# Order of front, router and first blocks in a vision layer with routed experts, with matmuls that nobody reads

### Which function is being tuned?

```python
h = _L0_tok_ref(x, W0, b0, W1, b1, W2, b2, Wf, bf, idx0, idx1, idx2)
h = jnp.concatenate([broadcast cls_tok, h], axis=1)              # 8 x 257 x 192
h = h + _L0_attn_ref(_layernorm(h), A_real, A_imag, B, C, log_delta)   # irfft(rfft(u) * rfft(K))
h = h + _L0_ffn_ref(_layernorm(h), w_fc, w_proj, w_gate)
# _L0_ffn_ref
router_logits = x @ w_gate                       # 8 experts, top 2, renormalised
h = gelu(x @ wf[expert])                         # 192 -> 768
o = sum over the two experts of p * (h @ wp[expert])   # 768 -> 192
```

### What was edited?

ScalarE makes the envelopes of the convolution's kernel ahead of the copies of level 1, and the raw rows of level 0 sooner; TensorE turns level 1 behind the matmuls of level 2, and takes some pieces of the bound and the first half of level 0 at other places; the second half of level 0 no longer waits for the transformed kernel or for the scale. The last tile's logits are taken ahead of the strips of the fourth pair, in other banks. The conversions of units have other places: units 3 and 4 behind the logits of the third pair, units 5 to 7 behind the router, 8 to 10 behind the first block's gates, and the rest one at a time, two in a block. `beside(n)` issues n matmuls of 128x128x128 into a bank that nobody reads before it is written again.

```diff
-READY_UNITS = 9
-UNIT_SLOTS = {i: (7 + 2 * i, 8 + 2 * i) for i in range(1, 7)} | {7: (21, 22, 23)}
+READY_UNITS = 11
+def units_beside(i):
+    first = READY_UNITS + 2 * i
+    return [n for n in (first, first + 1) if n < UNITS]
...
 # ScalarE, front
-            level12_patches()
-            xsines(0)
-            xsines(1)
-            xsines(2)
-            xsines(3)
-            level12()
+            level1_patches()
+            for k in range(4):
+                xsines(k)
+            level2()
             xenvelopes()
+            level1()
+            by_image(0)
             level12_fused()
-            by_image(0)
+            khat_inputs()
             turned(0, 0, B)
             fused(0)
-            khat_inputs()
+            khat_copies()
             by_image(1)
...
 # ScalarE, router and blocks
+            second_norm(3)
             strips(2)
-            second_norm(3)
             x_turned(3)
+            act.wait_ge(xt_ps, B // 2 + 1)
+            nc.scalar.activation(xt_last[:, 0], ps[:, 2, 0:B], ACT.Copy)
+            nc.scalar.activation(xt_last[0:D2, 1], ps[0:D2, 3, 0:B], ACT.Copy).then_inc(xt_sb, 1)
+            x_high(B // 2)
             strips(3)
-            high_parts(6, 7)
-            x_high(B // 2)
-            act.wait_ge(xt_ps, B // 2 + 1)
-            nc.scalar.activation(xt_last[:, 0], ps[:, 6, 0:B], ACT.Copy)
-            nc.scalar.activation(xt_last[0:D2, 1], ps[0:D2, 7, 0:B], ACT.Copy).then_inc(xt_sb, 1)
-            high_parts(8)
+            high_parts(*range(6, 9))
...
+            high_parts(9, 10)
...                                      # in gelu(i): behind the gelu, and behind the copy of hh
+                high_parts(*units_beside(i)[0:1])
...
+                high_parts(*units_beside(i)[1:2])
...
 # VectorE, router
             mean_times_root(2, n2, norm_ready)
-            low_parts(3, 4)
             n3 = second_stats(3)
             pair_logits(1)
             mean_times_root(3, n3, norm_ready)
             last_positions()
             pair_logits(2)
-            low_parts(5)
+            low_parts(3, 4)
...
+            own.sync()
+            dve.wait_ge(last_logit_ps, 1)
+            own.inc(v.tensor_copy(lg[0:B, 2 * B], ps[0:B, 2, P:P + NE]))
             pair_logits(3)
-            own.sync()
-            dve.wait_ge(logit_ps, B // 2 + 1)
-            own.inc(v.tensor_copy(lg[0:B, 2 * B], ps[0:B, 7, 0:NE]))
...
 # VectorE, blocks
-            low_parts(6, 7, 8)
+            low_parts(5, 6, 7)
             turned(0, 0)
             gates(0)
+            low_parts(8, 9, 10)
             turned(1, 1)
             gates(1)
             hidden(0)
+            low_parts(*units_beside(0)[0:1])
             for i in range(1, NBLK):
-                low_parts(*UNIT_SLOTS.get(i, ()))
                 if i + 1 < NBLK:
                     turned(i + 1, (i + 1) % 2)
                     gates(i + 1)
+                low_parts(*units_beside(i - 1)[1:2])
                 output(i - 1)
+                low_parts(*units_beside(i)[0:1])
                 hidden(i)
...
 # TensorE
+            def beside(n):
+                for _ in range(n):
+                    mm(ps[:, 1, 0:P], lhsT=ones16[:, :], rhs=ltri16[:, :], start=True, stop=True)
...
             pe.wait_ge(h_sb, 4)
             turn_level0(1)
+            fused(1)
             pe.wait_ge(khat_ready, 1)
-            pe.wait_ge(scale_ready, 1)
-            fused(1)
...
             logit_strips(2)
+            pe.wait_ge(h2_ready, B)
+            beside(18)
+            turn_x(3)
+            ...                              # the last tile's transposes, into banks 2 and 3
             logits_back(2)
-            turn_x(3)
+            beside(10)
             logit_strips(3)
+            ...                              # the last tile's logits
             logits_back(3)
...
+            pe.wait_ge(vec_own, marks["blocks"])
+            beside(40)
             for k in range(2 * TILES):
                 ...                          # the slots of the blocks
             ins.then_inc(slot_ps, 1)
+            beside(60)
```

More of the change, by code:

```diff
@@ L436, in vit_layer @@
         xt_ps, xt_sb, logit_ps = sem("xt_ps"), sem("xt_sb"), sem("logit_ps")
+        last_logit_ps = sem("last_logit_ps")
         strip_ps, strip_sb, lg_ready = sem("strip_ps"), sem("strip_sb"), sem("lg_ready")
@@ L475, in vit_layer @@
         block = ctx.enter_context(nc.Block())
+        marks = {}
         @block.sync
@@ L672, in xturns, with level1_patches @@
                 ins.then_inc(xturn_ready, 1)
-            def level12_patches():
+            def level1_patches():
                 act.wait_ge(raw1_in, 16 * 8)
@@ L678, in level12_patches, with level2 @@
                                      ACT.Copy).then_inc(byb1_ready, 1)
-                act.wait_ge(t1_ps, 1)
-                nc.scalar.activation(t1.rearrange("p b s -> p (b s)"), pf[0:96, 2048:3072], ACT.Copy).then_inc(t1_sb, 1)
-            def level12():
+            def level2():
                 act.wait_ge(tokw_in, 16 * TOKEN_LOADS)
@@ L688, in level12, with level1 @@
                                      ACT.Identity, bias=tb[:, 1:2]).then_inc(y2_sb, 1)
+                act.wait_ge(t1_ps, 1)
+                nc.scalar.activation(t1.rearrange("p b s -> p (b s)"), pf[0:96, 2048:3072], ACT.Copy).then_inc(t1_sb, 1)
+            def level1():
                 act.wait_ge(y1_ps, 1)
@@ L722, in khat_inputs, with khat_copies @@
                                      ACT.Copy).then_inc(kt_ready, 1)
+            def khat_copies():
                 act.wait_ge(khat_ps, 1)
@@ L732, in fused @@
                     ins = nc.scalar.activation(h[:, half, 2 * c:2 * c + 2, :].rearrange("p b d -> p (b d)"),
-                                               ps[:, 4 * half + c, 0:2 * D], ACT.Copy)
+                                               ps[:, c, 0:2 * D], ACT.Copy)
                     ins.then_inc(h_sb if half else h_copied, 1)
@@ L855, in gelu @@
                                      ACT.Gelu_apprx_tanh, scale=fc_back).then_inc(hs_ready, 1)
+                high_parts(*units_beside(i)[0:1])
                 act.wait_ge(ht_ps, i + 1)
                 nc.scalar.activation(hh[:, par].rearrange("p (k n) -> p k n", k=2), ps[:, 2:4, 0:H // 2], ACT.Copy, scale=h_scale).then_inc(hh_ready, 1)
+                high_parts(*units_beside(i)[1:2])
             for i in range(NBLK):
-                high_parts(*UNIT_SLOTS.get(i, ()))
                 gelu(i, i % 2)
@@ L974, in root @@
                 return n
-            dve.wait_ge(zs_ps, 1)
-            v.tensor_copy(z_shared[ROW0:P, :], ps[ROW0:P, 6, 0:D]).then_inc(zs_sb, 1)
             part_done(0)
@@ L982, in _ @@
             part_done(3)
+            dve.wait_ge(zs_ps, 1)
+            v.tensor_copy(z_shared[ROW0:P, :], ps[ROW0:P, 6, 0:D]).then_inc(zs_sb, 1)
             dve.wait_ge(zs_sb, 1)
@@ L1010, in _ @@
             own.inc(v.tensor_copy(ident16[:, :], ident))
+            own.inc(v.tensor_copy(ltri16[:, :], C["ltri"]))
+            own.inc(v.memset(ones16[:, :], 1.0))
+            own.inc(v.memset(ohb16[:, TILES], 0.0))
             def first_stats(c):
@@ L1165, in _ @@
             own.inc(v.tensor_copy(ids16, C["ids"]))
-            own.inc(v.tensor_copy(ltri16[:, :], C["ltri"]))
-            own.inc(v.memset(ones16[:, :], 1.0))
-            own.inc(v.memset(ohb16[:, TILES], 0.0))
+            own.sync()
+            dve.wait_ge(last_logit_ps, 1)
+            own.inc(v.tensor_copy(lg[0:B, 2 * B], ps[0:B, 2, P:P + NE]))
             pair_logits(3)
-            own.sync()
-            dve.wait_ge(logit_ps, B // 2 + 1)
-            own.inc(v.tensor_copy(lg[0:B, 2 * B], ps[0:B, 7, 0:NE]))
             dve.wait_ge(lg_ready, B // 2)
@@ L1224, in _ @@
             own.link(v.tensor_copy(slt_f[:, :], slt_i[:, :, :].rearrange("p k j -> p (k j)")))
+            marks["blocks"] = own.n
             own.link(v.tensor_tensor(ohb, bc(iota16[:, 0:NBLK], 1, 2 * TILES), bc(blk_f[:, :], 2, NBLK), ALU.is_equal))
@@ L1323, in _ @@
                 bounds(n)
[L1324 to L1328, removed]
             pe.wait_ge(tokw_in, 16 * TOKEN_LOADS)
@@ L1335, in _ @@
             ins.then_inc(y2_ps, 1)
+            pe.wait_ge(byb1_ready, 1)
+            for b in range(B):
+                k = 2048 + b * P
+                ins = nc.tensor.transpose(pf[0:96, k:k + P], byb1[:, b].rearrange("p g c -> p (g c)"), ident)
+            ins.then_inc(t1_ps, 1)
             for n in range(4, 7):
@@ L1365, in _ @@
             ins.then_inc(z_ps, 1)
-            turn_level0(0)
-            for n in range(10, 14):
-                bounds(n)
             pe.wait_ge(ytab_ready, 1)
             pe.wait_ge(xtab_ready, 4)
-            pe.wait_ge(t0_sb, 1)
             pe.wait_ge(zs_sb, 1)
@@ L1387, in fused @@
                         at = P * half
-                        ins = mm(ps[:, 4 * half + c, m * D:(m + 1) * D], lhsT=tok[:, 2 * c + m, at:at + P],
```

(28 more changed lines are left out.)

### Where does the old version spend its time?

One profiled execution on the slowest core, in us unless ns is written; L12 is line 12 of the kernel. 1 busy time (PEld: TensorE's weight loads), 2 busy tenths in 40 slices (PEclk: granted clock), 3 DMA queues, 4 the chain that ended last, 5 costly groups with the idle time before them and its releaser, 6 DMA issues.

```text
span 355.7 us, 7094 instructions
## 1 busy us (share of the span) xinstructions
PE 272.1 (76%) x2334; PEld 205.9 (58%) x2334; DVE 232.5 (65%) x535; ACT 171.8 (48%) x269; POOL 188.2 (53%) x151
## 2 busy tenths in 40 slices
PE   0523983978999997312278988999999999999960
PEld 0412943856555654112156766878887888788840
DVE  4999977245799987699649896445544554455430
ACT  5957676325450387510057784444444444444430
POOL 3888788760201333500607765667665766666431
PEclk9975585999999999555599999999999999999996
DMA  4993190830605223756447512333242333231300
GB/s 127 309 292 134 19 348 12 276 100 2 155 1 157 68 87 90 217 179 191 110 149 200 138 26 36 48 51 50 32 56 45 47 41 53 41 50 18 32 2 0
DMA packets 22815, 35.46 MB, mean 100 GB/s; under 512 B 5350, under 2 KB 16092, under 8 KB 22782
## 3 DMA queue, kind: packets, MB, share of 16 engines
q1 hardware_dynamic: 13406, 26.77, 24.5%
q0 software_dynamic: 9088, 7.65, 14.3%
q10 hardware_dynamic: 288, 0.59, 0.5%
HBM read 29.40 MB, written 7.16 MB: 103 GB/s over the span
## 4 chain that ended last, share of the span: by engine, by line
PE 64%; DVE 17%; ACT 9%; DMA 5%; issue 3%; POOL 0%; POOLq 0%; DVEq 0%; SPq 0%
PE ps L1559 18%; PE ps L1574 10%; PE ps L1582 7%; PE ps L1481 6%; PE ps L1569 5%; PE ps L1440 4%; ACT wroom L659 2%; DMA stage<-w_proj 2%; DVE wroom L1056 2%; PE ps L1333 2%; PE ps L1551 2%; ACT wroom L670 2%; PE ps L1350 2%; PE ps L1318 1%; DVE sroom L1231 1%
## 5 line engine op out<-in xcount | busy, mean ns | idle before, releaser
L621 POOL DMA_INDIRECT out<-sroom,idx x40 | 63.4, 1586 | 55.8 <-DVE sroom L1272 33.9
L1559 PE MATMUL ps<-wroom,sroom 128*128 x400 | 72.9, 330 | 5.8 <-DVE sroom L1257 3.4
L1279 DVE SCALAR_TENSOR_TENSOR sroom<-ps,wsc,sroom 128x768 f16<-128x768 f32 x40 | 40.7, 1018 | 41.6 <-ACT sroom L857 41.6
L612 POOL DMA_INDIRECT sroom<-x_rows,idx x40 | 46.5, 1163 | 34.4 <-DVE idx L1248 22.5
L857 ACT ACTIVATE sroom<-ps,wsc 128x768 f16<-128x768 f32 x40 | 36.0, 900 | 54.5 <-PE ps L1582 54.5
L854 ACT ACTIVATE sroom<-ps,wsc 128x768 f32<-128x768 f32 x40 | 35.9, 898 | 48.8 <-PE ps L1559 48.8
L1559 PEld LDWEIGHTS ps<-wroom,sroom 128*128 128x128 f16 x400 | 38.5, 99 | 29.9 <-issue 9.3
L581 POOL DMA_INDIRECT sroom<-px,id_sb x32 | 43.2, 1349 | 9.8 <-issue 9.8
L1574 PE MATMUL ps<-wroom,sroom 128*128 x480 | 46.5, 247 | 0.2 <-DVE sroom L1279 0.2
L1574 PEld LDWEIGHTS ps<-wroom,sroom 128*128 128x128 f16 x480 | 37.5, 98 | 3.1 <-issue 0.5
L588 POOL TENSOR_TENSOR rstd<-veps,mhalf 128x2 f32<-128x2 f32 (+3 forms) x11 | 9.7, 882 | 51.2 <-DVE veps L972 51.0
(11 more groups left out here) (272 smaller groups left out, 451.2 us busy)
## 6 DMA issues: line engine op xcount, KB each, us to landing
stage<-w_fc SPq DMA_DIRECT2D x5, 512.0 KB, 5.4
stage<-w_proj SPq DMA_DIRECT2D x5, 512.0 KB, 5.9
stage<-w_proj SPq DMA_DIRECT2D x4, 576.0 KB, 4.9
uroom<-w_fc SPq DMA_DIRECT2D x4, 512.0 KB, 8.5
uroom<-w_proj SPq DMA_DIRECT2D x4, 512.0 KB, 4.4
x_rows<-sroom SPq DMA_DIRECT2D x2, 800.0 KB
sroom<-w_fc SPq DMA_DIRECT2D x4, 384.0 KB, 3.3
sroom<-w_fc SPq DMA_DIRECT2D x8, 192.0 KB, 4.4
```

Of the source, the lines that this page charges most:

```text
L612: nc.gpsimd.indirect_dma_start(xs[:, r, :], None, x_rows, bass.IndirectOffsetOnAxis(ap=idx[:, i:i + 1].bitcast(U32), axis=0), bounds_check ...
L621: nc.gpsimd.indirect_dma_start(out_rows, bass.IndirectOffsetOnAxis(ap=idx[:, i:i + 1].bitcast(U32), axis=0), o_sb[:, i % O_RING, :], None, ...
L1279: v.scalar_tensor_tensor(out=hl[:, par].rearrange("p (k n) -> p k n", k=2), in0=ps[:, 2:4, 0:H // 2], scalar=h_scale, in1=hh[:, par].rearr ...
L1559: ins = mm(ps[:, half, 0:H // 2], lhsT=x3[:, par, x * P:(x + 1) * P], rhs=fc16[:, bass.ds(e * H + (w * N_FC + half * (H // 2)), H // 2)], ...
```

### How long did it take before?

| | us |
|---|---|
| median of 3 runs | 357.76 (357.52 to 359.44) |
| the profiled execution | 357.56 |
| its span in the trace | 355.7 |
| TensorE busy | 272.1 (76% of the span) |
| VectorE busy | 232.5 (65%) |
| GpSimd busy | 188.2 (53%) |
| ScalarE busy | 171.8 (48%) |
| mean granted TensorE clock | 0.89 of full speed |

### Did it help?

Run time went up by 3.5%.

| | before | after |
|---|---|---|
| median, us | 358.06 (357.52 to 359.44, 4 runs) | 370.58 (370.06 to 372.56, 4 runs) |
| ratio, with its 95% interval | | 1.0354 [1.0305, 1.0402] |
| the profiled execution, us | 357.56 | 370.73 |
| its span, us | 355.7 | 368.9 |

What follows compares the result with a forecast made beforehand. It took a serial path through TensorE, VectorE and the gathers to bound the kernel up to the first feed-forward block, then TensorE. Gathers +12, front -3 and blocks -3 made +6 us: 363.5 us, range 357.5 to 369.

Steps and rivals of the forecast that it cites:

- its sign: Whole kernel: slower, +6 us, chance 0.82; within 0.5% 0.08, faster by over 0.5% 0.10.
- the prediction's rival: Rows land early enough to hold nothing; front, router, clock and loop give 3 + 2 + 1 + 3 us: 349 us; faster 0.10.
- The front: Second turn of level 0, at 81.27 us, no longer stands behind the copies of the kernel's transform: 3 us gained.
- The router: Router sees the last logits sooner, though two conversions now stand ahead of it: 2 us gained.
- The transfers between: Low part of unit 5 to first gather: 3.7 MB need some 11 us, plus issue and landing; 170.8 to 183.5 us.
- The step that failed: First gather to first block: gathers start 12 us later, 9 after the front's credit; nothing added for a slower gather.
- The blocks: First block to ninth: about 4.5 us per block instead of 4.9, with two conversions fewer; 3 us come back.
- TensorE would not keep its clock: Ahead of the first block: TensorE waits some 10 us, so its extra matmuls won't keep that block's clock.

### Why was the prediction right in its sign and wrong in its size?

The prediction was 363.5 us (357.5 to 369), slower, for the reason that the runs bear out; 370.58 was measured, 12.5 us above before where 6 were forecast.

- **The main cause** is a wait in SyncE's program that the diff doesn't touch. The load of unit 11 uses the buffer of unit 5 and waits for its low part; the stores of out and of x_rows come behind that load in SyncE's order, and the first block's gathers wait for x_rows. The change moved the low part of unit 5 from ahead of the router to behind it, to 165.3 us, and the stores of x_rows left at 171.5 us instead of 155.1. With only the load of unit 11 issued behind the stores (and behind the loads of expert 4), the kernel took 347.26 us instead of 370.58; with only that low part moved late in the kernel before, it took 381.77 us in a single run. The wait, with what follows from it, costs the change 23 us: in the traces 16.5 up to the first gather, 4.7 from there to the first block and 2.6 in the blocks. All the rest of the change together is worth 3.25% (ratio 0.9675). So the prediction's rival, in which the rows land early and the kernel takes 349 us, is near what the change gives without this wait.
- **The front (a gain of 3 us was forecast)** gave 4.0: the second turn of level 0 began at 77.29 instead of 81.27 us, right behind the copy of the last raw rows to land. **The router (2 us)** gave 2.2: the indices came 6.2 us sooner, 4.0 of them the front's. By these two, the end of unit 5's low part was put at 167.8 us (170.8 less the front's 3), and came at 166.76.
- **The transfers between (12.7 us from the low part to the first gather)** took 14.8. The estimate divided 3.7 MB by the 330 to 370 GB/s of busy slices and left 1.7 us for issue and landing; SyncE alone spent 3.10 us on issuing the 6 KB store of the last rows, ahead of x_rows, as it had in the kernel before (3.09). The first gather was put at 180.5 us by these terms (183.5 less the front's 3), and came at 181.52: up to here the sum held to 1 us, in part by luck: the low part ended 1.0 us sooner than forecast, and the transfers took 2.1 us longer.
- **The step that failed** came behind that: the prediction took the distance from the first gather to the first block as it was before, and so put nothing for a slower gather. The gather landed in 7.67 us instead of 2.88. SyncE, once released, issued the loads of experts 4 and 5 right behind the stores, into the time of the gathers; in the kernel before, expert 4's had left from 157.69 to 161.4 us, long before the gathers. With these loads held until the first gather had landed, it took 2.80 us and the kernel 366.32 us. That is 4.8 us that the sum lacked. The trace of the kernel before already had the price: the gathers behind the first, issued from 172.71 us on beside the loads of expert 5, landed in 5.4 to 6.3 us (timeline, and the view of L612 from 172.5 to 180 us):

```profile
157.69 1.11 SPq L529 DMA_DIRECT2D hroom<-w_fc  x1
...
172.58 0.33 SPq L529 DMA_DIRECT2D uroom<-w_fc  x1
172.71 1.65 POOL L612 DMA_INDIRECT sroom<-x_rows,idx  x1 [0.30 <-issue]
...
DMA to landing us min/median/max: 5.4/6.0/6.3
```

- **The blocks (a gain of 3 us from the first to the ninth)** gave 1.75, 37.58 us instead of 39.33. That TensorE would not keep its clock was right: it idled 22 us ahead of the first block (some 10 were forecast), the first two ups, the first matmuls of a block, took 3.39 and 2.84 us (3.09 and 1.80 before), and the granted clock from 165 to 191 us was 0.63 of full speed, between its two levels of 0.50 and 1.00. With the load of unit 11 behind the stores, the first up took 1.81 us and the stretch 34.99. So the hold took 2.6 us there as well.
- **The matmuls without a reader** cost nothing that can be measured and, in the change as it stands, brought nothing: without them the kernel took 371.59 us, and the intervals overlap. With the load of unit 11 behind the stores, the last 60 of them ran from 162.60 to 167.22 us, the granted clock from 165 to 170 us was 1.00, and the first up at 169.89 took 1.81 us; in the kernel before, which has none of them, the clock from 171 to 176.1 us was 0.50 and the first up took 3.09. Whether they are what keeps the clock up to the first block there was not tried, and the 4.3 us that the blocks then gain aren't split between the clock and the new places of the conversions.

Together, 1.0 us at the gather's start, 4.8 in its landing and 1.25 in the blocks make 7.1 us; with the forecast of 6, 13.1 of the 13.2 us between the spans.

The Trainium skill says the same of the place of the wait: in "DMA: Bandwidth & Descriptors", section "Anatomy of one DMA — SWDGE (gpsimd path)", any wait on a semaphore is done by the issuing sequencer before dispatch, not by the DMA engines. The traces show it of SyncE: the next store of out was issued at 167.21 us, 0.4 us behind the released load, and at 142.33 us where that load stood behind it.

The same page, in the section "Queues, rings and completion order", says that a DMA engine takes turns between its queues, packet by packet. No run here shows the turns themselves; what the traces show is that the gathers and the loads are issued by two engines, GpSimd and SyncE, and that the gather landed in 7.67 us beside the loads and in 2.80 us without.

### What carries over to other kernels?

Before moving a producer, list every wait on its counter, on all engines, and read what stands behind each in its engine's program: here fifteen waits of loads that look harmless, one of them ahead of the store that the next stage needs. In an engine that only issues transfers, put those that wait for late counts behind those that somebody is waiting for. When a hold was released here, the load, the stores and the loads of five more units went out within 15 us, so price the transfers of the next stage beside that burst, not as they were before.

### What did the runs show of the hardware?

- A store of 6 KB, issued behind two stores of 768 KB, held SyncE's issue for about 3 us: 3.09 us before, 3.10 after, 2.78 in the change with the load of unit 11 behind the stores.
- The first indirect gather of 128 rows landed in 2.8 to 2.9 us where no load had been issued just ahead of it (2.88 before, 2.80 with the loads of experts 4 to 7 held), and in 7.6 to 8.4 us behind unit loads: 7.67 in the change, 8.36 in the change without the extra matmuls, 7.58 in the kernel before with the low part of unit 5 late. A later one among the held loads took 8.17 us.
- The transposes of the fourth pair's rows took 0.27 us each behind a wait of 1.39 us (the change without the extra matmuls, granted clock 1.00, which is 2.4 GHz), and 0.42 us each behind one of 1.42 us in the kernel before (0.50, 1.2 GHz). In these two traces the length of the wait just ahead does not tell which level a stretch gets.
